# Second attention: joined product moved to the end of a group, low parts first in the opening, twelve biases made in group 0

**Profile.** How to read it: one execution, slowest core, us unless ns; L and a number is a source line. 1 busy time by engine, 2 the same in 40 slices (tenths; PEclk the granted TensorE clock), 3 DMA queues, 4 the chain that set the end, 5 groups by cost and what they waited for, 6 DMA issues and landing times. The chain is left out here.

```text
span 1917.5 us, 31445 instructions
## 1 busy us (share of the span) xinstructions
PE 1736.9 (91%) x11414; PEld 1448.1 (76%) x11414; DVE 1103.0 (58%) x2724; ACT 881.3 (46%) x1852; POOL 744.5 (39%) x628
## 2 busy tenths in 40 slices
PE   6799999999999799999999999958888885699997
PEld 4678788788888678888888888845556564698987
DVE  3777667777777654444444444456676674354443
ACT  3667666766767332323233333216776563122221
POOL 2445544644555343434344444331120202155454
PEclk9899999999999799999999999988988787799999
DMA  5200000000000142322222221110011111333332
GB/s 157 105 1 2 1 1 2 2 1 2 1 2 1 55 110 79 86 87 86 87 86 86 85 87 62 45 50 15 16 49 26 36 28 49 113 101 95 93 94 22
DMA packets 91744, 100.84 MB, mean 53 GB/s; under 512 B 19775, under 2 KB 68288, under 8 KB 91592
## 3 DMA queue, kind: packets, MB, share of 16 engines
q1 hardware_dynamic: 77252, 86.94, 14.8%
q0 software_dynamic: 7296, 8.47, 2.2%
q10 hardware_dynamic: 7044, 3.43, 0.7%
HBM read 77.91 MB, written 17.47 MB: 50 GB/s over the span
## 5 line engine op out<-in xcount | busy, mean ns | idle before, releaser
L318 POOL TENSOR_TENSOR l_probs<-l_probs,l_inverses 128x512 f32<-128x512 f32 x256 | 260.8, 1040 | 297.0 <-DVE l_inverses L793 297.0
L1211 POOL TENSOR_TENSOR e_scaled<-e_gate,e_weight 128x512 f32<-128x512 f32 x132 | 170.7, 1294 | 344.6 <-ACT e_gate L1142 339.7
L1311 DVE TENSOR_TENSOR e_hidden<-psum,e_scaled 128x512 f32<-128x512 f32 x132 | 91.2, 691 | 318.3 <-POOL e_scaled L1211 318.1
L1142 ACT ACTIVATE e_gate<-psum 128x512 f32<-128x512 f32 x132 | 78.9, 598 | 401.7 <-PE psum L1023 401.6
L780 DVE TENSOR_REDUCE l_neg_max<-psum 128x2 f32<-128x1024 f32 x128 | 156.3, 1222 | 83.5 <-PE psum L478 83.0
L648 ACT CAST l_probsT_hi<-psum 128x512 fp32r<-128x512 f32 x256 | 139.4, 596 | 78.6 <-PE psum L486 78.4
L639 ACT ACTIVATE l_probs<-psum,l_neg_max 128x512 f32<-128x512 f32 x256 | 175.1, 698 | 0.6 <-DVE l_neg_max L780 0.6
L786 DVE TENSOR_TENSOR l_probsT_lo<-psum,l_probsT_hi 128x512 fp32r<-128x512 f32 x256 | 163.7, 674 | 12.1 <-ACT l_probsT_hi L648 12.0
L1023 PE MATMUL psum<-e_xT_hi,e_w_hi 128*128 128x512 f32 x528 | 166.4, 397 | 1.9 <-DVE e_hidden L1311 1.9
L1023 PE MATMUL psum<-e_xT_lo,e_w_hi 128*128 128x512 f32 x528 | 167.8, 399 | 0.0
L1023 PE MATMUL psum<-e_xT_hi,e_w_lo 128*128 128x512 f32 x528 | 166.1, 395 | 0.0
(11 more groups left out here) (289 smaller groups left out, 4180.7 us busy)
## 6 DMA issues: line engine op xcount, KB each, us to landing
e_weight<-comb_dram SPq DMA_DIRECT2D x264, 128.0 KB, 2.9
w<-in_w SPq DMA_DIRECT2D x16, 1024.0 KB, 5.7
e_w_raw<-in_w_gu SPq DMA_DIRECT2D x33, 256.0 KB, 3.3
dispatched_dram<-l_UT SPq DMA_DIRECT2D x8, 650.0 KB, 6.3
rows<-dispatched_dram SPq DMA_DIRECT2D x8, 650.0 KB, 7.9
e_w_raw<-in_w_d SPq DMA_DIRECT2D x33, 128.0 KB, 3.4
x<-in_hidden SPq DMA_DIRECT2D x4, 512.0 KB, 5.0
l_w_o<-in_w_o ACTq DMA_DIRECT2D x1, 2048.0 KB, 14.2
```

Source lines behind the costliest of these rows:

```text
L318: pool.tensor_tensor(probs[:, q, :], probs[:, q, :], inverses[:, k % 4, i:i + 1].to_broadcast([P, S]), ALU.mult).then_inc(scaled, 1)
L1211: pool.tensor_tensor(scaled[:, u, :], gate[:, u, :], weight[:, n % 4, :], ALU.mult).then_inc(scaled_done, 1)
```

**Timings so far.**

| | before |
|---|---|
| median of 3 runs (lowest, highest) | 1910.89 us (1908.95, 1914.72) |
| profiled execution, its span | 1919.26 us, 1917.5 us |
| busy PE / DVE / ACT / POOL | 1736.9 / 1103.0 / 881.3 / 744.5 us |
| first joined product starts, first scores start | 1278.70, 1293.01 us |
| last scores (with `low`) start | 1593.5 us |

**Task.**

```python
qkv = jnp.einsum('bsd,de->bse', x, W_qkv)
q, k, v = jnp.split(qkv, 3, axis=-1)
q, k, v = (to_heads(q), to_heads(k), to_heads(v))
attn = jnp.einsum('bhqd,bhkd->bhqk', q, k) / math.sqrt(HEAD_DIM)
attn = attn + alibi_bias(seq_len, N_HEADS)[None] + causal_mask(seq_len)[None, None]
attn = jax.nn.softmax(attn, axis=-1)
y = jnp.einsum('bhqk,bhkd->bhqd', attn, v)
y = y.transpose(0, 2, 1, 3).reshape(bsz, seq_len, n_embd)
return jnp.einsum('bsd,de->bse', y, W_o)
```

**Modification.** The joined product of group G+2 is issued at the end of step 7 of group G, with `high` and `low` after it; groups 0 and 1 are both made in the opening. There `low` of group 0 precedes the biases, and only the first four heads' biases are made; the other twelve are made two at a time in steps 0 to 5 of group 0. GpSimd copies both `low` parts ahead of its other preparation. The first expert's weights are loaded after group 1's moves. The side work of a sequence moves one step forward, and so does the wait for `normed`.

```diff
-        def steps(step, side):
+        def steps(step, side, late):
                 step(n, G, at)
                 if G >= NG:
                     side(G // NG - 1, (G % NG, at))
+                late(G, at)
 # sync
-                sp.dma_start(w1[:, :, :], ...).then_inc(first_loaded, 16)
-                sp.dma_start(w2[:, :, :], ...).then_inc(first_loaded, 16)
...
+                    if G == 1:
+                        sp.dma_start(w1[:, :, :], ...).then_inc(first_loaded, 16)
+                        sp.dma_start(w2[:, :, :], ...).then_inc(first_loaded, 16)
 # gpsimd
                 pool.memset(v_now[:, :, :, :, :], 1.0).then_inc(padded, 1)
+                copy_low(0)
+                copy_low(1)
+                pool.wait_ge(padded, 1)
+                for G in range(NG):
+                    stage_values(G)
...
-                    if G + 1 < GROUPS:
+                    if 2 <= G + 1 < GROUPS:
                         copy_low(G + 1)
 # tensor
-                    if at == 0 and G + 1 < GROUPS:
-                        ...
-                        queries_keys(G + 1)
...
-                    if at == 4 and G >= NG:
+                    if at == 3 and G >= NG:
                         pe.wait_ge(normed, G)
+                def late(G, at):
+                    if at == 7 and G + 2 < GROUPS:
+                        b, g = G // NG - 1, G % NG
+                        pe.wait_ge(normed, G)
+                        if b >= 0 and g == 0:
+                            pe.wait_ge(x_added, 2 * b + 2)
+                        if b >= 0 and g == 1:
+                            pe.wait_ge(logit_out, b + 1)
+                        if b >= 0 and g == 2:
+                            pe.wait_ge(before_out, b + 1)
+                        queries_keys(G + 2)
                 queries_keys(0)
+                pe.wait_ge(low_out, 1)
+                queries_keys(1)
                 scores(0)
 # scalar
-                    if at == 0 and G + 1 < GROUPS:
-                        highs(G + 1)
+                def late(G, at):
+                    if at == 7 and G + 2 < GROUPS:
+                        highs(G + 2)
                 highs(0)
+                highs(1)
 # vector
+                def bias(h):
+                    dve.tensor_scalar(biases[:, h, :], distance[:, :], float(slopes[h]), None, ALU.mult).then_inc(biased, 1)
                     copy(n)
+                    if n == GU - 4:
+                        dve.wait_ge(biased, H1)
                     maxes(n + 4)
                     maxes(n + 5)
+                    if G == 0 and at < 6:
+                        bias(HG + 2 * at)
+                        bias(HG + 2 * at + 1)
...
-                    if at == 0 and G + 1 < GROUPS:
-                        lows(G + 1)
+                def late(G, at):
+                    if at == 7 and G + 2 < GROUPS:
+                        lows(G + 2)
+                lows(0)
                 dve.wait_ge(far, 3)
-                for h in range(H1):
-                    if h == HG:
-                        lows(0)
-                    dve.tensor_scalar(biases[:, h, :], distance[:, :], float(slopes[h]), None, ALU.mult).then_inc(biased, 1)
-                dve.wait_ge(biased, H1)
+                for h in range(HG):
+                    bias(h)
+                lows(1)
+                dve.wait_ge(biased, HG)
 # side work on tensor, scalar and vector: one step earlier each, for example
-                    if at == (0, 4):
+                    if at == (0, 3):
                         turn_y(b, 0, ps_qk)
```

More of the change, by code:

```diff
@@ L1484, in _ @@
                 sp.dma_start(w_g[:, :, :], ins["w_g"].rearrange("(c p) k -> p c k", p=P)).then_inc(gate_loaded, 16)
-                sp.dma_start(w1[:, :, :], ins["w1"][0].rearrange("(c p) f -> p c f", p=P)).then_inc(first_loaded, 16)
-                sp.dma_start(w2[:, :, :], ins["w2"][0].rearrange("(c p) d -> p c d", p=P)).then_inc(first_loaded, 16)
                 outv = out.rearrange("b (t p) d -> p (b t) d", p=P)
@@ L1495, in _ @@
                         sp.dma_start(half_slot(high, G, j, 1), half_slot(high, G, j, 0)).then_inc(queries_moved, 16)
+                    if G == 1:
+                        sp.dma_start(w1[:, :, :], ins["w1"][0].rearrange("(c p) f -> p c f", p=P)).then_inc(first_loaded, 16)
+                        sp.dma_start(w2[:, :, :], ins["w2"][0].rearrange("(c p) d -> p c d", p=P)).then_inc(first_loaded, 16)
                     if G % NG == 2 and G > NG:
@@ L1543, in _ @@
                 pool.iota(token_int[:, :], pattern=[[P, NT]], base=0, channel_multiplier=1).then_inc(made, 1)
[L1544 to L1547, removed]
                 pool.wait_ge(made, 3)
@@ L1704, in step @@
                         turn_back(G - 1)
-                    if at == 4 and G >= NG:
+                    if at == 3 and G >= NG:
                         pe.wait_ge(normed, G)
+                def late(G, at):
[9 more added lines that the diff above has]
+                        queries_keys(G + 2)
                 def side(b, at):
+                    if at == (0, 3):
+                        turn_y(b, 0, ps_qk)
                     if at == (0, 4):
-                        turn_y(b, 0, ps_qk)
+                        turn_y(b, 1, ps_qk)
                     if at == (0, 5):
-                        turn_y(b, 1, ps_qk)
+                        project(b, 0, ps_qk)
                     if at == (0, 6):
-                        project(b, 0, ps_qk)
-                    if at == (0, 7):
                         project(b, 1, ps_qk)
+                    if at == (1, 3):
+                        turn_x(b, 0, ps_qk)
                     if at == (1, 4):
-                        turn_x(b, 0, ps_qk)
+                        turn_x(b, 1, ps_qk)
                     if at == (1, 5):
-                        turn_x(b, 1, ps_qk)
-                    if at == (1, 6):
                         route(b, ps_qk)
-                    if at == (2, 4):
+                    if at == (2, 3):
                         count(b, ps_qk)
                 queries_keys(0)
+                pe.wait_ge(low_out, 1)
+                queries_keys(1)
                 scores(0)
-                steps(step, side)
+                steps(step, side, late)
                 mixes(UNITS // HG - 1)
@@ L1802, in side @@
                 def side(b, at):
+                    if at == (0, 3):
+                        copy_y(b, 0, ps_qk)
                     if at == (0, 4):
-                        copy_y(b, 0, ps_qk)
-                    if at == (0, 5):
                         copy_y(b, 1, ps_qk)
-                    if at == (1, 2):
+                    if at == (1, 1):
                         root(b)
+                    if at == (1, 3):
+                        copy_x(b, 0, ps_qk)
                     if at == (1, 4):
-                        copy_x(b, 0, ps_qk)
-                    if at == (1, 5):
                         copy_x(b, 1, ps_qk)
-                    if at == (2, 0):
+                    if at == (1, 7):
                         exps_of_gates(b)
+                def late(G, at):
+                    if at == 7 and G + 2 < GROUPS:
+                        highs(G + 2)
                 act.wait_ge(row_scaled, 1)
                 highs(0)
+                highs(1)
                 exps(0)
                 exps(1)
-                steps(step, side)
+                steps(step, side, late)
                 copy_mixes(GROUPS - 1)
@@ L1836, in lows @@
                                              ALU.mult, ALU.subtract).then_inc(low_out, 1)
+                slopes = np.float32(2.0) ** (np.float32(-8.0) / np.arange(1, H1 + 1, dtype=np.float32))
+                def bias(h):
+                    dve.tensor_scalar(biases[:, h, :], distance[:, :], float(slopes[h]), None, ALU.mult).then_inc(biased, 1)
                 def maxes(n):
@@ L1977, in step @@
                     copy(n)
+                    if n == GU - 4:
+                        dve.wait_ge(biased, H1)
                     maxes(n + 4)
                     maxes(n + 5)
+                    if G == 0 and at < 6:
+                        bias(HG + 2 * at)
+                        bias(HG + 2 * at + 1)
                     if at == 2 and G > 0:
                         norms(G - 1)
-                    if at == 0 and G + 1 < GROUPS:
-                        lows(G + 1)
                 def side(b, at):
+                    if at == (0, 5):
+                        add(b, 0, ps_qk)
@@ L1986, in side @@
                     if at == (0, 6):
-                        add(b, 0, ps_qk)
-                    if at == (0, 7):
                         add(b, 1, ps_qk)
-                    if at == (1, 1):
+                    if at == (1, 0):
                         statistics(b)
-                    if at == (1, 3):
+                    if at == (1, 2):
                         normalise(b)
+                    if at == (1, 5):
+                        take_logits(b, ps_qk)
```

(21 more changed lines are left out.)

**After the run.** The kernel now needs 0.83% less time.

The changed kernel takes 1897.19 us (median of 5 runs, 1894.49 to 1900.36) where the kernel before takes 1909.16 us beside it (median of 5, 1908.68 to 1914.72). The ratio is 0.9917, with a 95% interval of 0.9895 to 0.9938. The medians differ by 12 us, and the ratio stands for about 16 us; 9 us were forecast.

The account below looks back on a forecast made before the run. Inside the second attention TensorE was taken to set the pace, held at group starts by waits for the chain's last moves. The terms 9 + 2 + 2 - 3 - 1 gave 9 us saved, so 1902 us, range 1894 to 1909 us.

Parts of the forecast that it names:

- The waits at the group starts are the cost, and an earlier chain removes them: Second attention, group starts: TensorE waits 10 times for the last moves, 24.9 us in all; the chain starts one step earlier.
- Nearly all 12.5 us of waits go, and 9 us of them return: Nine later group starts: nearly all 12.5 us of waits, 1.4 us each, expected to go; 9 us counted as time saved.
- Those waits go in the later groups too: All nine group starts after the opening: a step of about 2.4 us exceeds the mean wait of 1.4 us.
- The opening gains 2 us: Opening: without four biases ahead of low, the chain and the first scores come about 2 us earlier.
- Group 1's product, 2 us of TensorE, hides in the opening's wait: Group 1's product, 2.07 us of TensorE in group 0, falls into the opening's wait: 2 us saved.
- The twelve biases cost 3 us and the later weights 1 us: Group 0: 5.40 us of biases in six steps nearly fill VectorE, 3 us; weight load may hold ScalarE in step 6, 1 us.
- Group 0 keeps 20 us for eight steps of 2.4 us: Group 0: 20 us for eight steps, so about 2.4 us a step, more than the mean wait.
- The stalls around the product neither shrink nor grow: Around each group's product: VectorE's 2.3 us wait for high and ScalarE's wait for the product move with it, unchanged in size.
- The strongest way to end slower: At 14 group ends the product's stall costs TensorE about 1 us each, biases exposed: 19 us lost, 13 gained, 1917 us.

**Why the direction was right and the size too small.**

The main cause of the measured gain is a loop, not a row of waits. The second attention works through 16 groups of heads, one after the other. In the kernel before, a group's first scores are followed by the next group's joined product, 4.2 us later where TensorE's granted clock is full. From the product the chain of rounding, copying and moving lets the next first scores start 12 to 13 us later. That closes a loop of about 17 us, longer than the 14.7 us of work, and groups 1 to 3 took 17.13, 18.67 and 16.83 us. The change puts the product 2.0 to 2.4 us behind the scores; the chain then ends in time, and the same groups took 15.05, 14.71 and 14.75 us.

Runs show the loop from two sides. With the late product alone, and the old opening, the kernel was 0.9948 of before (0.9929 to 0.9967). With the product left in its place, and each move of the second round waiting for one move of the first instead of for all four, the second round started 2.4 instead of 3.8 us behind the first, and the kernel was 0.9896 (0.9871 to 0.9920). Cut at either place, the loop gave most of the gain or all of it (the whole change: 0.9917), and the new opening without the late product gave none, 0.9992 (0.9976 to 1.0008).

The step of the forecast that failed is its largest term, 9 us for the waits at the group starts; the rest of the sum erred by less. Point by point:

- *The waits at the group starts are the cost, and an earlier chain removes them.* The mechanism was right as far as it went: the chain of moves did hold the first scores, and the four waits that ended groups 0 to 3, 5.4 us, went.
- *Nearly all 12.5 us of waits go, and 9 us of them return.* This step failed, in what it counted. Only 5.0 of the 12.5 us went, 7.5 us are left, and yet the term measured about 12 us: groups 1 to 14 together fell from 270.19 to 259.21 us, 11.0 us, and group 0 lost its wait of 1.33 us. The term was priced by the recorded wait, 1.4 us on the mean, while the loop stood 2.3 us above the work (17 against 14.7 us) and groups 1 to 3 got 2 to 4 us shorter. Where the granted clock fell behind a wait, slow matmuls filled part of the next wait, so the rows show too little of it; and in group 2 TensorE also reached the next product later (6.17 us instead of 4.18), which made the loop longer. The profile before is of one execution, longer than the timed ones. With the new opening alone, at the time of the kernel before, groups 1 to 3 took 50.45 us instead of 52.63, so some 2 us of this may belong to that execution.
- *Those waits go in the later groups too.* They did not all go: before groups 8 and 12 TensorE waited 2.32 and 2.88 us before and 3.37 and 4.15 us after. GpSimd's eight indirect sends, 1.3 us each, stood ahead of the copy in that chain, so an earlier product could not help. With the sends put behind that copy the waits were 0.81 and 0.20 us and the kernel 0.9859 of before (0.9836 to 0.9882). Groups 4 to 14 together were only 2.9 us shorter after the change, less than the 5 us by which traces of kernels with the same time differ there.
- *The opening gains 2 us.* Right for the change: 14.31 to 12.26 us. With the new opening alone it was 13.32 us, as the first product ran at a lower clock.
- *Group 1's product, 2 us of TensorE, hides in the opening's wait.* Right in kind, too small: the row read for it holds two of the product's four matmuls. All four took 3.12 us in group 0, at a clock of 0.63:

```profile
1298.45 3.12 PE L1575 MATMUL psum<-xT,w_qk 128*128 128x512 f32 x4
```

- *The twelve biases cost 3 us and the later weights 1 us.* Both were charged too much, and the 1 us rested on no row. Making the biases in the opening again shortened group 0 from 15.49 to 14.04 us, so they cost about 1.4 us there. ScalarE's first conversion of the weights started at 1303.86 us, directly behind its copy: nothing was lost there.
- *Group 0 keeps 20 us for eight steps of 2.4 us.* That window was not the group: from its first scores to those of group 1 it is 18.46 us, and 20 us would be 2.5 us a step. The sum does not hang on it.
- *The stalls around the product neither shrink nor grow.* VectorE's wait for `high` fell from 34.5 to 24.1 us. That is not where the gain lies: with the two rounds of moves overlapped and the product left in its place it was still 33.1 us.
- *The strongest way to end slower*, the product's stall handed on to TensorE at each group's end, did not come: that wait of VectorE got smaller, and groups 1 to 3 each got shorter.

An estimate from these figures, 12.3 for the loop and its waits, 2.05 for the opening, 3.1 for the hidden product, less 1.4 for the biases, gives the 16.0 us that the stretch lost between the two profiles. All of the forecast's errors but one, the waits that stayed in later groups, made its sum too small.

The clock alone is not the main part. With a useless product in place of five of the waits the clock stayed at 1.00 in groups 1 and 2, and these still took 16.81 and 16.97 us; the kernel took 0.9994 of before (0.9977 to 1.0011). Groups 1 to 3 together were 1.6 us shorter by it, against 8.1 us by the change. How much of the gain in groups 4 to 14 under the overlapped moves is clock and how much is waiting stays open.

The Trainium skill's page "DMA: Bandwidth & Descriptors", section "Rules for kernel authors", says to issue a DMA early, compute, and wait on its semaphore late. The trace agrees: with the chain started one step earlier, its moves, of which those of the first round take 1.9 us each from issue to landing, cost no wait at the starts of groups 1 to 4.

**What to carry to other kernels.**

When an engine waits at every turn of a pipelined loop, add up the whole way from one turn's event back to the same event in the next, and compare it with the work of a turn (here 17 against 14.7 us); the recorded wait alone prices the fix too low where the clock falls behind it and slow work fills the next wait. Then cut the loop where it is cheapest: overlapping its two rounds of moves was worth at least as much here as issuing its head earlier. Before counting on the cut everywhere, look in each stretch for an engine whose own queue holds the chain, as GpSimd's sends did before groups 8 and 12.

**What the runs showed of the hardware.**

The granted clock falls in some short waits and not in others. Windows of 2 us of the kernel before around group 2's start at 1328.60 us (the wait of 1.96 us lies ahead of it):

```profile
1326.00:1328.00 2.00, 0.59 (x4) 0.20 (x2) 0.65 (x3) 2.00 (x5) 0.00 (x0) 1.00 0.17 37
1328.00:1330.00 2.00, 1.40 (x9) 0.75 (x10) 0.14 (x2) 0.10 (x1) 1.82 (x1) 0.52 0.00 0
1330.00:1332.00 2.00, 2.00 (x28) 1.46 (x27) 2.00 (x8) 1.41 (x3) 2.00 (x1) 0.50 0.02 4
...
1336.00:1338.00 2.00, 2.00 (x26) 1.31 (x24) 0.43 (x1) 1.16 (x3) 0.00 (x0) 1.00 0.00 0
```

It fell from 1.00 (2.4 GHz) to 0.50 (1.2 GHz) while TensorE was idle, and about 7 us passed until it was back, most of them full of work. A wait of 1.33 us at group 1's start was followed by no fall, nor was one of 1.93 us in the kernel with the new opening alone, where the windows of 2 us around it, 1340 to 1352 us, all have 1.00. The Trainium skill's page "TensorE: Matmul & The Clock Gate", section "HAM oscillation — how this bites in real kernels", describes tiles that start cold because each follows a wait for a DMA, of about 3 to 5 us in its example. The trace agrees in kind: group 2 started at half clock, though behind a shorter wait of 1.96 us. It also shows that a wait of nearly the same length, 1.93 us, need not do it.

VectorE was busy 2.00 of 2.00 us in several windows of group 0 with the biases in its steps (1298 to 1304 us of the changed kernel), and the group lost only about 1.4 us by it: a full engine beside TensorE cost much less here than its 4.6 us of added work, six pairs of biases at 0.76 us.
